# Two small attentions of a two-layer Perceiver block: scores over 32 rows, weighting in 32 columns, softmax in halves

## The edit

Both small attentions split the 128 rows of the array into four groups of 32 and take the score product of a head over the 32 rows that hold it and its neighbour; K (Q in the second) is masked by parity into two copies instead of eight. The weighted values are turned round: a head's V, padded to 32 columns with a column of ones for the sum, is the stationary operand, four heads go to four groups of 32 columns, and the result is copied out and transposed back. The local softmax (the causal mask in the second) goes in two halves. In the first, the query in token layout is no longer projected, the gates become two products, the latent attention goes ahead of the local one, and ScalarE takes some of the copies. The diff, cut (all lines that are added in the two attentions except buffer and semaphore names; of the lines taken out those of the products, masks and softmax):

```diff
-    softmax_exps("la.local", wide_a)
-    softmax_exps("la.lat", lat_s)
+    after(act, "la.pads")
+    after(act, "la.proj")
+    act.activation(v_pad[:, :, 0:16], ps_o[:, 0:D].rearrange("p (h d) -> p h d", h=HEADS), ACT.Copy)
+    act.activation(gv_pad[:, :, 0:16], ps_ring[0:64, 512:512 + P].rearrange("p (h d) -> p h d", h=8),
+                   ACT.Copy).then_inc(stage("la.vs"), 1)
     after(act, "la.gates")
     act.activation(gates[:, :], gates[:, :], ACT.Exp, scale=-1.0).then_inc(stage("la.gexp"), 1)
+    softmax_exps("la.lat", lat_s)
+    after(act, "la.lturned")
+    act.activation(lat_T, ps_s[0:64, 0:1024], ACT.Copy).then_inc(stage("la.lturned.sb"), 1)
+    after(act, "la.lpv")
+    act.activation(lat_o, ps_ring[:, 512:512 + 2 * P], ACT.Copy).then_inc(stage("la.lpv.sb"), 1)
+    softmax_exps("la.local0", wide_a[:, 0:1024])
+    softmax_exps("la.local1", wide_a[:, 1024:2048])
+    after(act, "la.remT")
+    act.activation(qT[:, 0, :], ps_ring[:, 512:512 + P], ACT.Copy).then_inc(stage("la.remT.sb"), 1)
+    after(act, "la.turned1")
+    act.activation(wide_b[:, 1024:2048], ps_s[:, 1024:2048], ACT.Copy).then_inc(stage("la.turned1.sb"), 1)
...
-    def head_queries(src, e, dst):
-        return dve.tensor_tensor(dst, src.unsqueeze(1).broadcast_to([P, 8, P]),
-                                 headmask[:, :].unsqueeze(2).broadcast_to([P, 8, P]), ALU.mult)
+    def clear_pads():
+        link(dve.memset(v_pad, 0.0))
+        link(dve.memset(v_pad[:, :, 16], 1.0))
...
+    arrived(dve, "la")
+    after(dve, "headmask")
+    after(dve, "parity")
+    for e in range(2):
+        for i in range(2):
+            link(dve.tensor_scalar(gate_w[:, e, i, :], headmask[:, :], gatecols[:, 2 * i + e:2 * i + e + 1], 4.0,
+                                   ALU.mult, ALU.mult))
+    clear_pads()
+    link(dve.memset(gv_pad, 0.0))
+    dve.memset(gv_pad[:, :, 16], 1.0).then_inc(stage("la.pads"), 1)
+    after(dve, "la.qk")
+    link(dve.tensor_scalar(qT[:, 0:2, :], ps_ring[:, 0:D].rearrange("p (c n) -> p c n", c=2), 0.25, None, ALU.mult))
+    for par in range(2):
+        ins = dve.tensor_scalar(kz[:, par, :, :], ps_ring[:, D:2 * D].rearrange("p (e k) -> p e k", e=2),
+                                parity[:, par:par + 1], None, ALU.mult)
+    ins.then_inc(stage("la.kz"), 1)
     after(dve, "la.proj")
...
-    link(head_queries(qT[:, 2, :], 0, kz[:, 0, :, :]))
-    link(head_queries(qT[:, 3, :], 1, kz[:, 1, :, :]))
-    dve.tensor_tensor(gkz, qT[:, 5, 0:64].unsqueeze(1).broadcast_to([P, 8, 64]),
-                      headmask[:, :].unsqueeze(2).broadcast_to([P, 8, 64]), ALU.mult).then_inc(stage("la.kz"), 1)
+    link(dve.tensor_scalar(qT[:, 4, :], ps_o[:, 512:512 + P], 0.25, None, ALU.mult))
+    for par in range(2):
+        ins = dve.tensor_scalar(gkz[:, par, :], ps_o[:, 512 + P:512 + P + 64], parity[:, par:par + 1], None,
+                                ALU.mult)
+    ins.then_inc(stage("la.gkz"), 1)
     after(dve, "consts")
     after(dve, "la.scores")
...
+    wide3 = wide_a.rearrange("p (h k) -> p h k", h=HEADS)
+    link(dve.tensor_tensor(wide3, ps_s[:, :].rearrange("p (h k) -> p h k", h=HEADS),
                            window[:, :].unsqueeze(1).broadcast_to([P, HEADS, P]), ALU.add))
...
-    softmax_head("la.local", wide_a, HEADS, P, neg[:, 2, :], den[:, :])
-    softmax_head("la.lat", lat_s, 8, 64, neg[:, 0, 0:8], rowsum[:, 0:8])
...
+    after(dve, "la.lat_scores")
+    dve.tensor_copy(gates[:, :], ps_ring[:, 256:288]).then_inc(stage("la.gates"), 1)
+    for i, bank in enumerate((ps_ring, ps_o)):
+        link(dve.tensor_tensor(lat_s[:, i * 256:(i + 1) * 256].rearrange("p (b n k) -> p b n k", b=2, n=2),
+                               bank[:, :].rearrange("p (b n k) -> p b n k", b=2, k=64)[:, :, 0:2, :],
+                               latmask[:, :].unsqueeze(1).unsqueeze(1).broadcast_to([P, 2, 2, 64]), ALU.add))
+    lat3 = lat_s.rearrange("p (h k) -> p h k", h=8)
+    link(dve.tensor_reduce(neg[:, 0, 0:8], lat3, AX.X, ALU.max, negate=True))
+    dve.tensor_tensor(lat3, lat3, neg[:, 0, 0:8].unsqueeze(2).broadcast_to([P, 8, 64]),
+                      ALU.add).then_inc(stage("la.lat.shifted"), 1)
+    link(dve.tensor_reduce(neg[:, 2, :], wide3, AX.X, ALU.max, negate=True))
+    for i in range(2):
+        part = slice(8 * i, 8 * i + 8)
+        dve.tensor_tensor(wide3[:, part, :], wide3[:, part, :],
+                          neg[:, 2, part].unsqueeze(2).broadcast_to([P, 8, P]),
+                          ALU.add).then_inc(stage(f"la.local{i}.shifted"), 1)
     after(dve, "la.gexp")
     link(dve.tensor_scalar(gates[:, :], gates[:, :], 1.0, None, ALU.add))
     link(dve.reciprocal(gates[:, :], gates[:, :]))
...
-    take("la.turned", wide_b, ps_s[:, :])
+    after(dve, "la.lback")
+    back = ps_ring[:, 0:256].rearrange("p (h w) -> p h w", h=8)
+    link(dve.reciprocal(rowsum[:, 0:8], back[:, :, 16]))
+    dve.tensor_tensor(rem.rearrange("p (h d) -> p h d", h=8), back[:, :, 0:16],
+                      rowsum[:, 0:8].unsqueeze(2).broadcast_to([P, 8, 16]), ALU.mult).then_inc(stage("la.rem"), 1)
+    after(dve, "la.turned0")
+    dve.tensor_copy(wide_b[:, 0:1024], ps_s[:, 0:1024]).then_inc(stage("la.turned0.sb"), 1)
     after(dve, "la.pv")
...
+    dve.tensor_copy(wide_o, ps_o[:, 0:512]).then_inc(stage("la.pv.sb"), 1)
+    after(dve, "la.back")
+    link(dve.reciprocal(den[:, :], ps_ring[:, 0:512].rearrange("p (n w) -> p n w", w=32)[:, :, 16]))
+    by_gate = lambda e, i: gates[:, e * 16 + i * 8:e * 16 + i * 8 + 8]
+    for e in range(2):
+        link(dve.tensor_tensor(rowsum[:, 8 * e:8 * e + 8].rearrange("p (r par) -> p r par", r=4),
+                               den[:, :].rearrange("p (r e par) -> p e r par", r=4, e=2)[:, e, :, :],
+                               by_gate(e, 0).rearrange("p (r par) -> p r par", r=4), ALU.mult))
+    for e in range(2):
+        link(dve.tensor_tensor(split_heads(attn, e), by_head(ps_ring[:, 0:512], e)[:, :, :, 0:16],
+                               rowsum[:, 8 * e:8 * e + 8].rearrange("p (r par) -> p r par", r=4)
+                               .unsqueeze(3).broadcast_to([P, 4, 2, 16]), ALU.mult))
     after(dve, "la.rproj")
...
+    for e in range(2):
+        link(dve.tensor_tensor(xn[:, e * P:(e + 1) * P].rearrange("p (h d) -> p h d", h=8),
+                               ps_o[:, 512 + e * P:512 + (e + 1) * P].rearrange("p (h d) -> p h d", h=8),
+                               by_gate(e, 1).unsqueeze(2).broadcast_to([P, 8, 16]), ALU.mult))
     dve.tensor_tensor(xn[:, :], xn[:, :], attn, ALU.add).then_inc(stage("la.attn"), 1)
     take("la.attnT", xT[:, :, :], ps_ring[:, 0:D].rearrange("p (c n) -> p c n", c=DC))
...
+    clear_pads()
...
-    link(head_queries(sp_z[:, 0:P], 0, kz[:, 0, :, :]))
-    head_queries(sp_z[:, P:2 * P], 1, kz[:, 1, :, :]).then_inc(stage("l1.qz"), 1)
+    for par in range(2):
+        ins = dve.tensor_scalar(kz[:, par, :, :], sp_z[:, 0:D].rearrange("p (e q) -> p e q", e=2),
+                                parity[:, par:par + 1], None, ALU.mult)
+    ins.then_inc(stage("l1.qz"), 1)
     after(dve, "l1.scores")
...
+    for i in range(2):
+        cut_ = slice(i * 1024, (i + 1) * 1024)
+        dve.tensor_tensor(wide_a[:, cut_].rearrange("p (h k) -> p h k", h=8),
+                          ps_s[:, cut_].rearrange("p (h k) -> p h k", h=8),
+                          causal[:, :].unsqueeze(1).broadcast_to([P, 8, P]),
+                          ALU.mult).then_inc(stage(f"l1.causal{i}"), 1)
     after(dve, "l1.pv")
...
+    dve.tensor_copy(wide_o, ps_o[:, 0:512]).then_inc(stage("l1.pv.sb"), 1)
+    after(dve, "l1.back")
+    link(dve.tensor_scalar(den[:, :], ps_ring[:, 0:512].rearrange("p (n w) -> p n w", w=32)[:, :, 16], 1e-6, None,
+                           ALU.add))
     link(dve.reciprocal(den[:, :], den[:, :]))
...
+    for e in range(2):
+        ins = dve.tensor_tensor(split_heads(xn, e), by_head(ps_ring[:, 0:512], e)[:, :, :, 0:16],
+                                den[:, :].rearrange("p (r e par) -> p e r par", r=4, e=2)[:, e, :, :]
+                                .unsqueeze(3).broadcast_to([P, 4, 2, 16]), ALU.mult)
+    ins.then_inc(stage("l1.attn"), 1)
...
+    def head_scores(left, right):
+        for e in range(2):
+            for par in range(2):
+                for r in range(4):
+                    n = r * 4 + e * 2 + par
+                    group = slice(32 * r, 32 * r + 32)
+                    ins = pe.matmul(ps_s[:, n * P:(n + 1) * P], left(e)[group, :], right(par, e)[group, :],
+                                    start=True, stop=True)
+        return ins
+    def head_values(src, groups):
+        for g in groups:
+            for j in range(4):
+                n = g * 4 + j
+                h = j // 2 * 8 + g * 2 + j % 2
+                ins = pe.matmul(ps_o[32 * j:32 * j + 32, g * P:(g + 1) * P], v_pad[:, h, :],
+                                src[:, n * P:(n + 1) * P], start=True, stop=True)
+        return ins
...
```

(111 more changed lines are left out.)

40 lines of the change are left out of this document (4 added, 36 removed).

## The program it belongs to

```python
# first small attention (prefix "la" in the kernel): a local window, plus 64 latents
sc = jnp.einsum('bhnid,bhnjd->bhnij', Qb, Kw) / np.sqrt(D).astype(np.float32)
sc = jnp.where(mask[None, None], sc, -jnp.inf)
p = jax.nn.softmax(sc, axis=-1)
out = jnp.einsum('bhnij,bhnjd->bhnid', p, Vw)
...
lsc = jnp.einsum('bhsd,bhnd->bhsn', GQ, GK) / np.sqrt(LAT_HD).astype(np.float32)
lsc = jnp.where(lmask[None, None], lsc, -jnp.inf)
lp = jax.nn.softmax(lsc, axis=-1)
rem = jnp.einsum('bhsn,bhnd->bhsd', lp, GV)
rem = rem.transpose(0, 2, 1, 3).reshape(Bx, Sx, LATENT_DIM) @ r_out_w
...
gl = jax.nn.sigmoid(jnp.einsum('bhsd,hd->bhs', Q, gate_local_w))[..., None]
gr = jax.nn.sigmoid(jnp.einsum('bhsd,hd->bhs', Q, gate_remote_w))[..., None]
out = gl * local + gr * rem
return out.transpose(0, 2, 1, 3).reshape(Bx, Sx, D_MODEL) @ w_out

# second small attention (prefix "l1"): linear attention, causal, qf and kf are softplus + EPS
kv = kv + jnp.einsum('bhd,bhe->bhde', kt, vt)
z = z + kt
num = jnp.einsum('bhd,bhde->bhe', qt, kv)
den = jnp.einsum('bhd,bhd->bh', qt, z) + EPS
```

## The kernel as it stood

| | |
|---|---|
| time before, median of 3 runs | 1728.91 us (1726.27 to 1729.47) |
| profiled execution: its own time | 1726.66 us |
| profiled execution: span | 1723.9 us |
| granted TensorE clock, mean over the span | 0.953 |
| busy TensorE / VectorE / ScalarE / GpSimd | 87% / 69% / 61% / 46% |
| chain that ended last, by engine | TensorE 53%, VectorE 16%, ScalarE 11%, issue 10%, DMA 6% |

### Profiler output for the unedited kernel

The page is one execution under the profiler, slowest core; times in us unless marked ns, Lnnn a source line. Parts: engine busy times, 40 slices in busy tenths (PEclk is TensorE's granted clock), DMA queues, the critical chain, the costliest instruction groups (busy, mean ns, idle before and its releaser), DMA issues.

```text
span 1723.9 us, 43087 instructions
## 1 busy us (share of the span) xinstructions
PE 1493.3 (87%) x17105; PEld 969.0 (56%) x17105; DVE 1195.1 (69%) x2623; ACT 1048.3 (61%) x2111; POOL 789.3 (46%) x746
## 2 busy tenths in 40 slices
PE   4898898999898854785899999999999999984899
PEld 2565665666566543674455555555555555553798
DVE  3688888888888855435677777777777777765333
ACT  1787887788888840341566666666666666661365
POOL 2677787778787840000344444444444444450000
PEclk9999999999999976798999999999999999997799
DMA  6667877786778672450898799888889899872496
GB/s 205 129 162 162 169 165 162 163 174 171 166 172 169 142 186 104 143 175 1 167 166 159 152 160 170 156 167 157 150 164 170 160 162 156 154 122 95 146 316 225
DMA packets 736251, 275.59 MB, mean 160 GB/s; under 512 B 667482, under 2 KB 725556, under 8 KB 735796
## 3 DMA queue, kind: packets, MB, share of 16 engines
q1 hardware_dynamic: 736052, 272.85, 73.1%
HBM read 92.83 MB, written 12.98 MB: 61 GB/s over the span
## 4 chain that ended last, share of the span: by engine, by line
PE 53%; DVE 16%; ACT 11%; issue 10%; DMA 6%; POOL 3%; SPq 1%; DVEq 0%; POOLq 0%; ACTq 0%
PE ps_ring L1372 12%; PE ps_o L1449 10%; PE ps_s L1412 5%; PE ps_o L1578 5%; DMA probsT<-expert_w 5%; DVE probsT L921 4%; PE ps_s L1420 3%; PE ps_s L1550 3%; DVE vals L921 3%; PE ps_s L1329 2%; ACT vals L763 2%; PE ps_ring L1323 2%; PE ps_o L1372 2%; ACT kT L790 2%; POOL expert_w L700 2%
## 5 line engine op out<-in xcount | busy, mean ns | idle before, releaser
L1372 PE MATMUL ps_ring<-w,ctxT 128*128 128x512 f16 (+1 forms) x1848 | 363.7, 333 | 21.9 <-DVE kT L935 8.1
L948 DVE CUSTOM_DVE_ANT_0 masked_s<-ps_s,pad,neg 128x896 f32<-128x896 f32 x224 | 256.8, 1147 | 78.0 <-issue 55.0
L1372 PEld LDWEIGHTS ps_ring<-w,ctxT 128*128 128x128 f16 x1848 | 160.9, 98 | 177.3 <-issue 26.7
L698 POOL CAST expert_w<-probs 128x896 f16<-128x896 f32 x112 | 104.2, 930 | 326.1 <-ACT probs L790 326.1
L763 ACT ACTIVATE vals<-ps_ring 128x256 f16<-128x256 f32 (+1 forms) x254 | 121.0, 476 | 196.8 <-PE ps_ring L1372 163.9
L790 ACT ACTIVATE probs<-masked_s,neg 128x896 f32<-128x896 f32 x224 | 233.8, 1044 | 5.2 <-DVE neg L948 4.7
L700 POOL TENSOR_TENSOR expert_w<-probs,expert_w 128x896 f16<-128x896 f32 x112 | 211.7, 1891 | 9.1
L921 DVE SCALAR_TENSOR_TENSOR vals<-ps_ring,vals 128x256 f16<-128x256 f32 (+1 forms) x254 | 137.4, 541 | 93.6 <-ACT vals L763 92.6
L1449 PE MATMUL ps_o<-probsT,vals 128*32 128x128 f16 (+1 forms) x6328 | 161.6, 224 | 32.9 <-DMA probsT<-expert_w 22.7
L1449 PEld LDWEIGHTS ps_o<-probsT,vals 128*32 128x32 f16 (+1 forms) x6328 | 140.1, 105 | 66.0 <-issue 59.6
L921 DVE SCALAR_TENSOR_TENSOR probsT<-ps_ring,probsT 128x384 f16<-128x384 f32 (+1 forms) x224 | 135.7, 616 | 10.0 <-ACT probsT L763 9.2
(11 more groups left out here) (348 smaller groups left out, 2860.4 us busy)
## 6 DMA issues: line engine op xcount, KB each, us to landing
expert_w<-in_L_ffn_W_dram SPq DMA_DIRECT2D x32, 1024.0 KB, 5.9
third<-in_ctx_dram SPq DMA_DIRECT2D x14, 896.0 KB, 6.7
kept_ctxT<-ctxT SPq DMA_DIRECT2D x14, 896.0 KB, 8.6
expert_w<-in_L_ffn_W_in_dram SPq DMA_DIRECT2D x8, 1024.0 KB, 6.0
expert_w<-in_L_ffn_W_out_dram SPq DMA_DIRECT2D x8, 1024.0 KB, 5.7
ctxT<-kept_ctxT SPq DMA_DIRECT2D x14, 512.0 KB, 4.9
ctxT<-kept_ctxT SPq DMA_DIRECT2D x14, 384.0 KB, 3.9
probsT<-expert_w SPq DMA_TRANSPOSE x168, 3.6
```

The source lines that it names most:

```text
L698: pool.tensor_copy(hi, whole(L, h)).then_inc(L.lead, 1)
L948: dve.tensor_tensor_reduce(masked_s[:, n, :], ps_s[:, 1024 * n:1024 * n + BLK], added, 1.0 if L.masked else -1.0, neg[:, (m + 2) % 3, h:h ...
L1372: ins = pe.matmul(dst, ctxT[:, x, c, t * P:(t + 1) * P], w16[:, c, y, half * w:(half + 1) * w], start=i == 0, stop=i == len(passes) - 1 an ...
```

## Measured

Faster: a run takes 1.6% less time than it did.

| | before | after |
|---|---|---|
| time, median (lowest to highest), 4 runs each | 1728.41 us (1726.27 to 1729.47) | 1700.70 us (1699.63 to 1702.34) |
| ratio of after to before, 95% interval | | 0.9842 (0.9825 to 0.9859) |
| profiled execution: time / span | 1726.66 / 1723.9 us | 1701.17 / 1699.4 us |
| granted TensorE clock, mean | 0.953 | 0.955 |

What follows compares the result with a forecast made beforehand. The prediction took the two small attentions' serial chains, with no engine full, to set the end time. Gains of 10, 14 and 8 us summed to 32, so 1697 us, between 1686 and 1710; faster had chance 0.94.

Steps and rivals of the forecast that it cites:

- serial chains on one tile: Both small attentions: no engine is full, each link ends the next one's wait, so what leaves the chain leaves the end time.
- First attention up to the scores: First small attention, first projection to window add: masks beside projections and shorter score products, 19.5 to 9 us, gain 10.
- The mis-sized term: First small attention's score products: sixteen 32-row products need 2 to 3.5 us instead of 5.7, overlapping four at a time only in part.
- From the window add to the mix: First small attention, softmax to mixing: free sums, gates off VectorE, latent products earlier, overlapping halves, 37 to about 23 us, gain 14.
- The values: First small attention's weighted values: 7.01 us becomes about 2.5, minus 1.5 for copying and turning back.
- The 10 us put down for VectorE's softmax steps: First small attention, window add to mix: the softmax steps on VectorE still add up to some 10 us.
- Second attention, a gain of 8: Second small attention: scores 5.96 to about 2.5 us, values 7.02 to about 3.5 with copies, masking saves 1.6.
- Slower if the experts began at a lower clock: Experts: shorter stages leave TensorE at its lower clock, costing about 50 us over 24 experts, giving 1745; slower had chance 0.03.
- Everything behind it moves forward: Steps behind the small attentions: they move forward by whatever is cut from the chains, 32 us in sum.

## Looking back

### Why the prediction was right, and what it missed

The kernel went from 1728.4 to 1700.7 us; 1697 with 1686 to 1710 was predicted. The main cause of the gain is the one that was named: both small attentions are serial chains on one tile, and the change shortened them by 36.7 us in the trace (28.7 in the first, 8.0 in the second). Putting the second attention alone back into its old form lengthened its step by 9.6 us and the kernel by 9.4. The first was not put back alone; its 28.7 us are the difference of two traces.

- *First attention up to the scores, 19.5 to 9 us, a gain of 10.* It is 7.2 us, a gain of 12.2. The mis-sized term is the score products: 1.15 us where 2 to 3.5 was assumed, because I took them as overlapping only in part and did not ask for the clock. With the same products ordered so that four neighbours share their 32 rows, they took 2.76 us. And TensorE no longer pauses for 6.0 us ahead of them, and they ran at the full clock, where the old ones had 0.64 of it on average; in the second attention, at half clock, the same sixteen took 2.13 us, inside the assumed bounds.
- *From the window add to the mix, 37 to 23 us, a gain of 14.* It is 20.3 us, a gain of 16.6. The values came to 1.63 us instead of 7.01, where 2.5 was assumed; copying out and turning back cost 1.4, as assumed. The 10 us put down for VectorE's softmax steps are the 10.0 us up to the local exponent, but VectorE was ready with the first half 1.9 us before it; what the exponent waited for was ScalarE's copy of the latent values ahead of it. The halves are worth only 1.5 to 2.4 us of it: made to wait for each other, they lengthened the stretch from the projections to the next normalisation from 31.5 or 32.4 to 33.9 us.
- *Second attention, a gain of 8.* It is 8.0 us. Scores 5.96 to 2.13 us, values 7.02 to 1.12 plus 1.83 for copying and turning back, masks 2.48 to 0.63; clearing the pads takes 0.6 back, and the transposed projections ran at the lower clock (5.43 us instead of 4.26).
- *Slower if the experts began at a lower clock, 1745 us.* It did not come: the 8 experts took 63.1 us instead of 62.2, and the 48 products of an expert 2.68 us, as before.
- *"Everything behind it moves forward", and so 32 us.* This step failed. It looked at the path of the two attentions alone and took the rest as fixed. The attentions gave more than the sum, 36.7 us, and the two cross attentions, which the change does not touch, took 13.1 back in the profiles of before and after: the first was 8.9 us longer, the second 4.2 (4.4 lost at its end, 0.2 gained ahead of it). That 1697 came within 4 us of the measured time is luck in part: two errors of opposite sign, 5 us too little from the attentions and nothing for the rest.

The larger loss: smaller buffers ahead of the large one, `expert_w`, moved it from a multiple of 256 bytes to 192 past one, and every transposing DMA that reads it in the first cross attention got 0.5 us longer (shortest 3.40 to 3.93 us, median 3.5 to 4.2); TensorE waited 30.3 instead of 22.7 us for them. With 64 spare bytes that put the buffer back the changed kernel took 1692.97 us, 7.7 less, and the old kernel with its buffer moved in the same way took 3.5 us more (ratio 1.0030, 1.0008 to 1.0053). 4 to 8 us is thus what it costs; the 8.9 us in the profiles of before and after hold some chance too. The Trainium skill, page "DMA: Bandwidth & Descriptors", section "How a descriptor splits into AXI transactions", says that a transaction must start at an address that is a multiple of 256 bytes, so that a 256-byte descriptor 192 bytes past one becomes two; by its count of beats, as an estimate, that is 14 instead of 8. The traces agree with the direction, and show 16% on the shortest DMA (3.40 to 3.93 us), not 75%.

The smaller loss: at the end of the second cross attention 4.4 us were lost (19.3 us instead of 14.9 from the issue of the last transposing DMA to the next normalisation). A 16 KB packet of TensorE's code, which took a DMA engine for 0.92 us, fell into that DMA, which took 5.57 instead of 4.04 us; TensorE then ran its next products at the lower clock for 10.2 instead of 3.4 us. With 100 more TensorE instructions placed some 880 us earlier in the run the packet fell elsewhere, the DMA took 4.03 us and the stretch 14.9 us. The time of that kernel was 1689.09 us (1686.68 to 1695.28) against 1692.97 (1692.19 to 1693.65) without the 100, which is not clear of the noise. There is one such packet for every 257 instructions of TensorE in the traces, and the change adds 145 of these to 35,037, which moves the packets against the data. The Trainium skill, page "Advanced Engine Details and Errata", section "ISA Cache", gives a line of 16 KB, 256 instructions; the traces agree with it (137 packets for 35,182 instructions).

Left open: how the gain on the values divides between running side by side and the smaller stationary operand (with two in a row in the same group of columns they took 1.70 us, about as long as the 1.63 of the changed kernel; the weight loads filled all 7.01 us of the old products and 0.59 of the 1.01 us of the first half of the new ones, which points to the smaller operand but does not measure it); whether the score products need neighbours in different row groups or with outputs in different places; and how much the lower clock, apart from the DMA, cost at the end of the second cross attention.

### What to carry to other kernels

When a change alters the size of any buffer, look at where the buffers allocated behind it come to lie: one that DMAs transpose from in 256-byte pieces belongs on a multiple of 256 bytes, and 64 spare bytes were worth 7.7 us here. In a serial stage on one tile, small products that can be spread over row groups should be issued so that neighbours use different groups, and here also wrote 512 columns apart (1.15 against 2.76 us for the same sixteen). Times of products are to be compared at the same granted clock. A forecast summed along the changed stage is not yet one for the kernel: compare the untouched stages of both traces first, before explaining a total.

### What the hardware showed that was not expected

- A transposing DMA of 128 x 1792 two-byte elements between two places of SBUF took 3.4 us at best from a buffer on a multiple of 256 bytes and 3.9 us from one 192 (or 96) bytes past it, in old and new code alike.
- TensorE's program code shares the 16 DMA engines with the data: a 16 KB packet took 0.9 to 2.3 us (median 0.96), and the transposing DMAs from `w` in the second cross attention took 4.0 to 6.4 us (median 4.7) when one was under way at the same time, 4.0 to 5.0 (median 4.04) when none was. Which DMA it hits moved when 100 instructions were added to TensorE's.
- Sixteen float32 products with 32 rows and 128 moving columns took 1.15 us in all in four row groups at the full clock (2.13 at half), where four products of 128 rows and 512 columns had taken 5.74 at a granted clock of 0.64 on average, about 3.7 at the full one (an estimate, 5.74 times 0.64).
